# Last column group: a half inverse one unit later, scatters dealt out anew, X reloaded in two parts

## The diff under test

- For g = 6, the second half of the inverse is done one unit later, after the products of the last unit (on TensorE, and with it its copies on ScalarE and VectorE).
- The scatters of g = 6 are issued by GpSimd, not SyncE. Those of g = 7 are dealt out as 3 to SyncE, 3 to GpSimd, 2 to ScalarE, not 4 to SyncE and 4 to ScalarE. The semaphore of g = 6 goes; it shares that of the even groups.
- Half of the reload of X (the ring quarters 1 and 2, whose units are through) is issued while the products of unit 15 run, not after the last scatter.
- In `inverse_rows` ScalarE splits the weights after four slabs, not before the first.

```diff
--- before.py
+++ after.py
@@ -149,7 +149,6 @@
         self.x_back = [self.sem(f"x_back{r}") for r in range(RING)]
         self.raw_in = self.sem("raw_in")
         self.rows_in = [self.sem(f"rows_in{k}") for k in range(2)]
-        self.next_last_in = self.sem("next_last_in")
         self.last_in = [self.sem(f"last_in{t_}") for t_ in range(TPB)]
 
     def load_table(self, n, func):
@@ -318,9 +317,8 @@
             return 6 if u == 1 else 4
 
         def scatter(eng, g, k):
-            landed = {NG - 2: sh.next_last_in, NG - 1: sh.last_in[k]}.get(g, sh.rows_in[g % 2])
             eng.dma_start(XS[g:P:NG, B * k:B * (k + 1), :].rearrange("p b c -> p (b c)"),
-                          d3[g % 2][k:P:TPB, :]).then_inc(landed, 16)
+                          d3[g % 2][k:P:TPB, :]).then_inc(sh.last_in[k] if g == NG - 1 else sh.rows_in[g % 2], 16)
 
         block = ctx.enter_context(nc.Block())
 
@@ -354,14 +352,20 @@
                     sp.wait_ge(mixed, STEP * (u - 2) + i + 1)
                     load_piece(u, i)
 
+            def again(u, half):
+                r = u % RING
+                sp.dma_start(X[:, B * (2 * r + half):B * (2 * r + half + 1), :], x_v[2 * r + half]).then_inc(sh.x_back[r], 16)
+
+            for n, (u, half) in enumerate(itertools.product((UNITS - 4, UNITS - 3), range(2))):
+                sp.wait_ge(mixed, STEP * (UNITS - 2) + 2 * n + 1)
+                again(u, half)
             for n, (dst, src) in enumerate(sh.mlp_loads("L0_conv_")):
                 sp.wait_ge(mixed, STEP * (UNITS - 1) + n + 1)
                 sp.dma_start(dst, src).then_inc(sh.raw_in, 16)
-            for g in (NG - 2, NG - 1):
-                sp.wait_ge(d3_v, 2 * (g + 1))
-                sp.wait_ge(d3_a, 2 * (g + 1))
-                for k in range(TPB) if g < NG - 1 else range(0, TPB, 2):
-                    scatter(sp, g, k)
+            sp.wait_ge(d3_v, 2 * NG)
+            sp.wait_ge(d3_a, 2 * NG)
+            for k in (0, 3, 6):
+                scatter(sp, NG - 1, k)
 
         @block.gpsimd
         def _(pool):
@@ -381,10 +385,10 @@
 
             n_vectors = sh.load_vectors(pool)
 
-            for g in range(NG - 2):
+            for g in range(NG):
                 pool.wait_ge(d3_v, 2 * (g + 1))
                 pool.wait_ge(d3_a, 2 * (g + 1))
-                for k in range(TPB):
+                for k in range(TPB) if g < NG - 1 else (1, 4, 7):
                     scatter(pool, g, k)
             pool.wait_ge(sh.vectors_in, 16 * n_vectors)
 
@@ -472,13 +476,13 @@
                 for g in range(NG):
                     if u == last_of[g] + 1:
                         inverse_out(g, 0)
-                    if u == last_of[g] + (2 if g < NG - 2 else 1):
+                    elif u == last_of[g] + 2:
                         inverse_out(g, 1)
             for half in range(2):
                 inverse_out(NG - 1, half)
             act.wait_ge(d3_v, 2 * NG)
             act.wait_ge(d3_a, 2 * NG)
-            for k in range(1, TPB, 2):
+            for k in (2, 5):
                 scatter(act, NG - 1, k)
 
         @block.vector
@@ -700,14 +704,14 @@
         def _(sp):
             for k in range(TPB):
                 sp.wait_ge(sh.last_in[k], 16)
-            for k in range(TPB):
-                sp.dma_start(sh.X[:, B * k:B * (k + 1), :], x_v[k]).then_inc(sh.x_back[k // 2], 16)
+            for r in (0, RING - 1):
+                for k in (2 * r, 2 * r + 1):
+                    sp.dma_start(sh.X[:, B * k:B * (k + 1), :], x_v[k]).then_inc(sh.x_back[r], 16)
 
         @block.tensor
         def _(pe):
             for s in range(2):
-                pe.wait_ge(sh.rows_in[s], 16 * TPB * (NG // 2 - 1))
-            pe.wait_ge(sh.next_last_in, 16 * TPB)
+                pe.wait_ge(sh.rows_in[s], 16 * TPB * (NG // 2 - s))
             for k in range(TPB):
                 pe.wait_ge(sh.last_in[k], 16)
 
@@ -728,8 +732,10 @@
                                          ps[:, 4 * (k % 2) + q, 0:2 * C].rearrange("p (t c) -> p t c", t=2),
                                          ACT.Copy).then_inc(xs_done, 1)
 
+            for k in range(4):
+                slab(k)
             high_parts(nc.scalar, act, splits, sh.raw_in, 16 * len(loads), w_hi)
-            for k in range(TPB):
+            for k in range(4, TPB):
                 slab(k)
             sh.load_table(0, ACT.Sqrt)
```

## What the kernel has to compute

```python
# layer 0
xn  = layernorm(x, norm1_w, norm1_b)
xf  = rfft2(xn, axes=(1, 2), norm="ortho")            # 8 x 32 x 17 x 192, complex
o1  = einsum("bhwni,hwnio->bhwno", xf, w1c) + b1c     # own 24 x 24 blocks for each (h, w)
o1  = relu(o1.real) + 1j * relu(o1.imag)
xs  = irfft2(o1, s=(32, 32), norm="ortho")
xm  = layernorm(xs, norm2_w, norm2_b)
x   = xs + x + gelu(xm @ mlp_w1 + mlp_b1) @ mlp_w2 + mlp_b2
# layer 1: layernorm, a gated scan of 8 steps, then a second MLP of the same size
```

## The kernel as it stood

| | |
|---|---|
| time, median of 3 runs (lowest, highest) | 1180.32 us (1178.18, 1180.83) |
| the profiled execution: its own time, span | 1178.18 us, 1176.4 us |
| busy: PE, DVE, ACT, POOL | 91%, 68%, 62%, 30% |
| scatters issued by POOL (L322) | 48, mean 483 ns of one issue |
| reloads of x into X (SP queue) | 8 of 768.0 KB, median 9.6 us to landing |

### Profiler output for the unedited kernel

The page is one execution under the profiler, slowest core; times in us unless marked ns, Lnnn a source line. Parts: engine busy times, 40 slices in busy tenths (PEclk is TensorE's granted clock), DMA queues, the critical chain, the costliest instruction groups (busy, mean ns, idle before and its releaser), DMA issues. The chain is left out here.

```text
span 1176.4 us, 25740 instructions
## 1 busy us (share of the span) xinstructions
PE 1073.1 (91%) x9160; PEld 824.8 (70%) x9160; DVE 802.3 (68%) x2102; ACT 726.2 (62%) x1325; POOL 347.3 (30%) x373
## 2 busy tenths in 40 slices
PE   2659999997899999999799999999999699999998
PEld 1349988885588888888555655655654488888887
DVE  4746465553578877776688699699699567666665
ACT  2647565554666677666676567566635266766665
POOL 1260111122222222221337347258158211111110
PEclk9879999898899999999899999999999699999999
DMA  6888799767400000000100000000000000000001
GB/s 133 282 204 178 146 179 177 149 124 202 136 1 0 0 0 0 0 0 0 48 1 1 1 1 1 1 1 1 1 1 1 1 14 27 27 27 27 27 27 41
DMA packets 140217, 64.21 MB, mean 55 GB/s; under 512 B 115824, under 2 KB 134928, under 8 KB 140128
## 3 DMA queue, kind: packets, MB, share of 16 engines
q1 hardware_dynamic: 133176, 38.31, 15.8%
q0 software_dynamic: 5248, 17.68, 5.6%
q10 hardware_dynamic: 1712, 7.11, 1.9%
HBM read 44.21 MB, written 12.58 MB: 48 GB/s over the span
## 5 line engine op out<-in xcount | busy, mean ns | idle before, releaser
L1086 PE MATMUL L_conv_ps<-w2hl,L_conv_hhi 128*128 128x384 f32 x768 | 228.1, 365 | 7.8 <-DVE X L986 7.2
L902 ACT ACTIVATE L_conv_hf<-L_conv_ps,L_conv_b 128x512 f32<-128x512 f32 x192 | 131.9, 687 | 150.5 <-PE L_conv_ps L1067 142.2
L976 DVE TENSOR_TENSOR L_conv_hlo<-L_conv_hf,L_conv_hhi 128x512 fp32r<-128x512 f32 x192 | 139.5, 741 | 104.6 <-ACT L_conv_hhi L911 101.9
L1086 PE MATMUL L_conv_ps<-w2hl,L_conv_hlo 128*128 128x192 f32 x768 | 188.3, 252 | 0.0
L855 POOL TENSOR_TENSOR X<-X,L_conv_b 128x192 f32 x128 | 72.5, 598 | 358.0 <-DVE L_conv_xn L961 358.0
L1201 POOL TENSOR_TENSOR sc_lo<-XS,sc_hi 128x512 fp32r<-128x512 f32 x96 | 142.4, 1498 | 114.4 <-ACT sc_hi L1277 114.4
L1086 PEld LDWEIGHTS L_conv_ps<-w2hl,L_conv_hhi 128*128 128x128 f32 x768 | 144.2, 188 | 13.7 <-DVE L_conv_hlo L976 7.2
L1086 PEld LDWEIGHTS L_conv_ps<-w2hl,L_conv_hlo 128*128 128x128 f32 x768 | 146.2, 191 | 0.0
L1277 ACT ACTIVATE sc_hi<-XS 128x512 fp32r<-128x512 f32 x144 | 87.6, 629 | 81.9 <-DVE XS L1342 27.6
L634 PE MATMUL psF<-spectrum,X 100*24 100x64 f32 x4352 | 128.3, 290 | 7.7 <-issue 5.0
L634 PEld LDWEIGHTS psF<-spectrum,X 100*24 100x24 f32 x4352 | 121.4, 121 | 17.0 <-issue 16.4
(11 more groups left out here) (150 smaller groups left out, 2143.3 us busy)
## 6 DMA issues: line engine op xcount, KB each, us to landing
X<-in_L_conv_w SPq DMA_DIRECT2D x136, 144.0 KB
XS<-in_x POOLq DMA_DIRECT2D x8, 768.0 KB, 6.6
rows_spectrum<-XS POOLq DMA_DIRECT2D x8, 768.0 KB, 4.3
d<-rows_spectrum ACTq DMA_DIRECT2D x8, 768.0 KB, 5.0
X<-in_x SPq DMA_DIRECT2D x8, 768.0 KB, 9.6
out<-X SPq DMA_DIRECT2D x15, 384.0 KB, 2.6
XS<-d POOLq DMA_DIRECT2D x48, 96.0 KB, 4.4
spectrum<-in_L_conv_mlp_w SPq DMA_DIRECT2D x2, 576.0 KB, 6.8
```

The costliest lines, as they stand in the source:

```text
L902: nc.scalar.activation(hf[:, m % 3, :], ps[:, RB + m % 2, :], gelu, bias=b1[:, m:m + 1]).then_inc(act1, 1)
L976: nc.vector.tensor_tensor(hlo[:, m, :], hf[:, m % 3, :], hhi[:, m, :].bitcast(F32), ALU.subtract).then_inc(h_lo, 1)
L1086: mm = pe.matmul(o, x, w, start=(m == 0 and n == 0), stop=(m == MT - 1 and n == 1), skip_group_check=True)
```

## Expected

One chain was taken to set the time: TensorE's products, last inverse, copies into d, last scatters, barrier, first row product. Terms -3.0 + 0.6 - 0.3 + 0.15 gave about -2.6 us: 1177.6 us, range 1175.3 to 1180.2.

## On the chip

The edit cost 0.69% of the run time.

The changed kernel takes 1186.82 us (median of 6 runs, 1185.28 to 1188.25), the kernel before beside it 1177.83 us (6 runs, 1176.02 to 1180.83). The ratio is 1.0069 with a 95% interval of 1.0053 to 1.0087: slower by 0.7%, about 8 us. The profiled execution of the changed kernel took 1189.59 us, with a span of 1187.8 us.

A forecast was written before the change was run, and what follows sets the result against it.

The forecast's parts named there:

- the step from the last scatter to the first row product: Column stage to inverse row stage: queues done by about 277.3 us, first slab there near 278.9, start moves by about 2.7 us.
- the earlier reload of X fills idle DMA time and gains nothing: Reload of X during the last unit's products: uses idle DMA time; GpSimd's first addition waited for VectorE, so no gain.
- The late half of the inverse: Next to last inverse, second half: moved into TensorE's 2.39 us wait for the last transpose, it takes about 3.0 us off.
- The copy that now stands ahead of the last inverse: Between the last transpose and the last inverse: one 0.55 us copy gives 0.6 us back.
- The split of the weights after four slabs: Inverse row stage: takes ScalarE some 2.7 us, nearly all caught up by the end; 0.1 to 0.2 us lost.
- The way of ending slower that the prediction named: GpSimd's eleven queued scatters land 6.7 us after issue, late split holds TensorE's banks: about 1182.5 us; slower by over 0.2%: 0.08.

## Afterwards

### Why the prediction was wrong

It forecast 1177.6 us, a gain of about 2.6 us; the change cost some 8 us. Two steps of it failed, one term was mis-sized, and two steps held.

**Main cause: the step from the last scatter to the first row product failed.** The prediction had the three queues done with their issues some 2 us after the last copy into d, then only the landing of the data to wait for, and so a start moved forward by about 2.7 us. It named the barrier in its chain and gave it no cost. In the trace the gap from the last copy into d to the first row product grew from 3.73 to 11.76 us, by 8.0 us. All scatters were issued by 283.88 us and all data had moved by about 287 us, but the barrier at the end of the block opened only at about 293 us. What held it is GpSimd's DRAIN, the instruction with which an engine ends a block: it took 9.42 us and ended at 292.61 us, where those of the other four engines took 0.37 to 1.03 us. So a block does not end when every engine has issued all that is its own, as is said of the kernel before at the start; GpSimd was through with its issues 8.73 us before its DRAIN ended. In the four kernels in which GpSimd issued a scatter late, the first row product came 0.44 to 0.55 us after the end of this DRAIN, and 8.5 to 9.2 us after the end of GpSimd's last issue, whether it had issued eleven late scatters or a single one. The kernel before with one of its last 16 scatters given to GpSimd was 0.47% slower (interval 0.25 to 0.70), with a gap of 9.49 us. The changed kernel with GpSimd's late scatters put back on SyncE and ScalarE had a gap of 5.34 us and was only 0.14% slower than before (-0.08 to 0.36), against 0.69% with the whole change. In the kernel before, GpSimd's last issue ended at 259.63 us and its DRAIN, of 8.46 us, at 267.46 us, some 14 us ahead of the first row product, so it cost nothing:

```profile
255.83 3.80 POOL L322 DMA_DIRECT2D XS<-d  x8 [17.96 <-DVE d L568]
```

The prediction read only the 0.48 us of each issue and the landing. The DRAIN is not of a fixed size: with the early reload under way at GpSimd's last issue it took 13.53 us (the kernel before with the early reload alone) and 14.26 us (the changed kernel with the late scatters off GpSimd), and in all eight kernels it ended 4.7 to 7.3 us after the last packet of GpSimd's DMAs. What it waits for in that time no run took apart.

The Trainium skill, "Perfetto Trace Analysis", section "DMA Instruction — SWDGE (GPSIMD)", says that the end which the profiler gives for such an instruction is when the last descriptor is written, not when the data have moved. The trace agrees: the last issue ended at 283.88 us and its data moved until about 287 us. The further 5.8 us to the first row product lie behind both of these.

**The second cause: "the earlier reload of X fills idle DMA time and gains nothing" was half of the truth.** It gained nothing, but it was not free. With it TensorE stopped for 0.59 and 5.44 us in the midst of the last unit's products, waiting for no engine and no semaphore; they took 13.97 us and not 7.41. With the early reload alone, in the kernel before, there was a stop of 3.73 us and the kernel was 0.51% slower (0.28 to 0.75). With all of the change but the early reload the 256 products ran in 7.36 us. That what TensorE lacked were its own instructions is shown by the packets that carry them. The trace has a queue of its own for instruction packets, of 16,384 bytes each. In the changed kernel such packets moved at 260.10 to 261.06 us and at 268.83 to 270.11 us, and the products went on at 262.42 and at 271.64 us, 1.4 and 1.5 us behind the end of a packet. Between the two stops lie exactly 128 products, which with a weight load each are 256 instructions. The 29th product begins such a block of 128 (the 25th where the half inverse is not moved, as four products of it then stand ahead). In the five kernels without the early reload the next instruction packet began to move 0.28 to 0.81 us after this product, and nothing stopped. In the three kernels with it the packet began 5.03 to 6.41 us after this product, and each of them stopped exactly 128 products on. So the reload delayed the packet, and the late packet stopped the products. Where in the DMA engines the delay arises was not measured.

The Trainium skill, "Runtime: NRT & Kernel Launch", section "Instruction fetch mechanics", says that an engine's instructions come in blocks of 16 KiB, or 256 instructions, over a DMA queue, and that this is mostly hidden. The block size agrees with the packets and with the 128 products; hidden it was in the kernel before, and not where four loads of 768 KB ran beside it.

**The late half of the inverse did what was said.** Moving it behind the last unit's products took out TensorE's wait of 1.40 us and its 1.56 us of work; in the changed trace those products start 1.5 us after the first half began, and they did so in each run that kept the move.

**The copy that now stands ahead of the last inverse was mis-sized.** It was to give 0.6 us back. Yet the stretch from the end of the products to the last copy into d became shorter, 6.56 us and not 7.46. The last eight inverse products took 4.54 us in the kernel before, at a mean granted clock of 0.63 between TensorE's two levels of 1.2 and 2.4 GHz, after an idle time of 2.39 us. In the changed kernel, right behind the moved half, they took 3.09 us at the full clock; with both losses taken away, behind the moved half and a wait of 1.48 us, 3.09 us too. The 1.45 us gained there outweigh the copy, and the prediction had no term for them.

**The split of the weights after four slabs cost nothing,** as said: from the first row product to the last copy into XS it took 24.09 us before and 23.90 us after.

**The way of ending slower that the prediction named** had the right engine but the wrong mechanism: scatters that land up to 6.7 us after their issue, and 2 us lost. The landing was within 5.8 us; the 8 us were the barrier's. With both causes taken away, only the late half and the late split left, the kernel ran at 0.9974 of the time before (0.9948 to 1.0), about 3 us faster. That this is near the 2.6 us forecast for the whole change is partly luck. From the first half of the next to last inverse to the last copy into d it took 15.46 us and not 19.31, a gain of 3.85 us where 2.4 were forecast; but the gap from that copy to the first row product was 4.70 and not 3.73 us, a loss of 1.0 us where a gain of 0.3 was forecast (SyncE, with the eight scatters of g = 6 right ahead of its last four, issued until 281.48 us).

### What to carry to other kernels

An engine that only issues can still set when a block ends: before a last DMA goes to GpSimd, look at how long after GpSimd's last issue the next barrier opens. Here the last issue needed 9 us of slack behind it, and 13 to 14 us where bulk loads ran at the time; without that slack another queue was the better one. A share of DMA time that looks idle may be what instruction loading lives on: where TensorE runs thousands of short unrolled products, a bulk load beside them can stop it. The profile showed this as idle time "issue" in the middle of a group, and the time from the start of a block of 128 products to the next instruction packet told the cause. If a change bundles several moves, put each on its own path to the end; here a gain of 3 us lay under two losses that together made some 11 us.

### What the runs showed of the hardware

- The barrier behind a block in which GpSimd issued DMAs late opened, and the next TensorE product started, 8.46 us after the end of its last issue with one late scatter, 8.93 us with eight, and 9.17 and 9.18 us with eleven. GpSimd's DRAIN at the block's end filled this time: 8.25 to 9.42 us in these four kernels, and 13.53 and 14.26 us in two where four loads of 768 KB were under way at its last issue. The DRAINs of the other engines in the changed kernel took 0.37 to 1.03 us.
- With bulk loads running, TensorE stopped for 3.73 to 5.44 us among products of which one started every 29 ns (each is 290 ns long in the profile), and went on 1.3 to 1.5 us after an instruction packet of 16,384 bytes had moved. The packet began to move 5.03 to 6.41 us after the start of a block of 128 products, against 0.28 to 0.81 us without these loads. In the kernel with both causes taken away the idle time "issue" among such products from 240 to 300 us was 0.2 us.
- The last eight inverse products took 4.54 us at a mean granted clock of 0.63, behind 2.39 us of idle time, and 3.09 us at 1.00, behind other products and at most 1.48 us of idle time.
